# A fused perceiver layer: row scale ahead of head scales, sums ahead of outputs, gathering spread over two latent layers

## The chip, the cores and the metric

One Trainium2 chip (trn2), eight cores, one batch element of the eight on each; no core talks to another. A time is the device time of the slowest core in microseconds (us). The kernel before takes 91.38 us (median of 3 runs, 91.28 to 91.72). In the text TensorE is PE of the profile, VectorE is DVE, ScalarE is ACT, GpSimd is POOL and SyncE is SP.

## The reference, cut to what matters

For each of the 8 batch elements there are 64 query rows `x` of 256 features and a context of 1601 rows. Three blocks follow one another, each on a layer norm of its input and added to it:

```python
x = x + xattn(layernorm(x), ctx, ctx)        # 16 heads of 16, biases, softmax over 1601 keys
h = layernorm(x)                             # latent attention: two layers over the 64 rows
h = h + global_latent(rmsnorm(h, norm1_w))   # layer 0: keys and values through a latent of 64
h = h + local_gqa(rmsnorm(h, norm2_w))       # layer 1: window 64, so all causal pairs
x = x + h
x = x + ffn(layernorm(x))                    # one of 8 experts for each row, by the router
```

Both attention layers have 16 query heads and 4 key/value heads of 16. Queries and keys are turned (rope), and each head of each row is divided by its root mean square (`qk_norm`): these are the head scales. The `rmsnorm` in front of a layer divides each row by its root mean square: this is the row scale. The head norm would take the row scale out again, so the kernel leaves the row scale out of queries and keys (only the small constant `eps_h` of the head norm is corrected by it) and multiplies it onto the values alone. The softmax isn't shifted by a maximum here; its sums are made by matmuls with ones.

## The kernel before, in words

Five engines run their own instruction lists; every hand-over is a semaphore (`wait_ge` in front of the reader, `then_inc` on the writer), written out by hand. Up to about 60 us of the span the cross-attention runs: context split into high and low parts, keys, values, row maxima, scores, `probs`, weighted values, in the order of the list `ORDER`. The diff doesn't touch it. What follows is one chain of small steps on 64 rows, laid out as 128 partitions (two halves of the heads or features, 64 rows each):

- `project_out(0)`, `project_out(1)` (L575): output projection of the cross-attention; the second half waits for `o_n` of VectorE (L1007). `keep_clock(n)` (L424) issues n matmuls of 512 columns on constants into a bank that nobody reads, so that TensorE isn't idle while it waits.
- `h_t[0]` (L1059), then for each layer L: projections of queries and keys into `qk_ps` (L682), sums of squares of the rows into `ss_ps` (L638), values into `v_ps` (L682 again).
- ScalarE squares the queries and keys (L893; the tile `squares` lies over the buffer `raw` and has that name in the profile). VectorE sums the squares head by head into `ms_h` (L1071), makes `eps_h` from the row sums (L1074), and turns queries and keys (L1076 to L1079). ScalarE's helper `inv_sqrt` takes a logarithm (L799) and an exponential (L801): first `ln_h`, `r_h`, the head scales; then `log_u`, `scale`, the row scale. `v_bd` (L908, two instructions) is the values times the row scale, laid out block by block.
- VectorE multiplies the head scales onto the keys, `kn` (L1083), and the queries, `qn` (L1086).
- TensorE writes the causal mask into the score banks (L694), then transposes `kn` (L698) and `qn` (L701, L702). The first transpose waits for `kn_ready` and for `vone_ready`, the values. ScalarE copies the first two transposes into `kq_t` (L912), VectorE the third (L1089). Scores: L715.
- In layer 0 alone, ScalarE makes `a_scale` (L799, L801) from sums spread over all partitions; GpSimd makes from it `a_t` (L405) and `x1a_t` (L408), the layer norm of the row, and the row plus that norm, which the residual needs.
- ScalarE takes the exponential of the scores in two parts, `e_s` (L920, r = 0 and 1). `weigh_latent` (L733) has TensorE make, for each part, the sums (with `one_bd`) and the outputs (with `v_bd`). ScalarE makes `ol_log`, `ol_rec` from the sums (L924, L926), VectorE `ol_t` from both (L1092).
- Layer 0 projects `ol_t` back (L750) to `h_t[1]`; layer 1 adds its own projection (L665) to a bank `x2_ps` in which the whole of `x` after both layers is gathered: column of means (`gather_means`), `x1a_t` (`gather_residual`, L660), layer 0 (`gather_latent(0, e)`, L665), layer 1 (`gather_latent(1, e)`). All of this gathering stands in layer 1, in TensorE's waits.
- Router, experts, weights and output follow from 81 us on. The diff doesn't touch them.

Every DMA load is issued by SyncE at the start; the one store is at the end.

Of the kernel before, what the change touches and what calls it, by code (L numbers as in the profile page):

```python
# [13 lines left out]
ALU = mybir.AluOpType  # L14
ACT = mybir.ActivationFunctionType
AX = mybir.AxisListType

P = 128
CORES, NQ, D, T = 8, 64, 256, 1601
H, DH = 16, 16  # L20
# [10 lines left out]
DM = D + 1  # L31
# [98 lines left out]
def perceiver(nc, io):  # L130
    with ExitStack() as ctx:
# [8 lines left out]
        ident = const[:, C_IDENT:C_HEAD]  # L140
# [278 lines left out]
        def _(pe):  # L419
# [201 lines left out]
            project_out(0)  # L621
            pe.wait_ge(small_ready, 2)
            project_out(1)

# [23 lines left out]
            def gather_means():  # L648
                for i in range(4):
                    for tok in halves:  # L650
                        pe.matmul(x2_ps[tok, D:DM], o_n[:, i // 2, i % 2, :], wo_pad[:, i, D:DM], start=(i == 0), stop=False,
                                  skip_group_check=True)
                for part in (bv_wo_hi, bv_wo_lo):
                    pe.matmul(x2_ps[:, D:D + 2], ones[:], part[:, D:D + 2], start=False, stop=False, skip_group_check=True)

            def gather_residual():
                pe.wait_ge(x1a_ready, 1)
                for e in range(DC):
                    for tok in halves:
                        pe.matmul(x2_ps[tok, e * P:(e + 1) * P], x1a_t[:, e, :], ident, start=False, stop=False,  # L660
                                  skip_group_check=True)
# [7 lines left out]
            for L in range(2):  # L669
# [16 lines left out]
                if L == 0:  # L686
                    sum_squares_spread()
                    keep_clock(3, bank[7])
                else:
                    gather_means()  # L690
                    gather_residual()
                    pe.wait_ge(el_ready, 2)
# [10 lines left out]
                if L == 0:  # L703
                    keep_clock(2)
                else:
                    pe.wait_ge(wo_centred, 6)
                    gather_latent(0, 0)
                pe.wait_ge(qt_ready, n)
                pe.wait_ge(kt_ready, n)
                for r in range(2):  # L710
# [6 lines left out]
                    ins.then_inc(sl_full, 1)  # L717
                if L == 0:
                    keep_clock(1, bank[1])
                else:  # L720
                    gather_latent(0, 1)

# [17 lines left out]
                weigh_latent(0, sums)  # L740
                weigh_latent(0, outputs)
                pe.wait_ge(el_ready, 2 * L + 2)
                weigh_latent(1, sums)
                weigh_latent(1, outputs)
                keep_clock(2, bank[1])
                pe.wait_ge(olt_ready, n)
# [44 lines left out]
        def _(act):  # L791
# [96 lines left out]
            for L in range(2):  # L888
# [4 lines left out]
                act.activation(squares[:], qk_ps[:, 0:QKH], ACT.Square).then_inc(sq_ready, 1)  # L893
                act.wait_ge(ms_h_ready, n)
                act.wait_ge(eps_ready, n)
                inv_sqrt(r_h[:], ln_h[:], ms_h[:], r_h_ready, 1.0 / DH, eps_h[:, L:L + 1])
                act.wait_ge(ss_full, n)
                factor, at = ((1.0 + RMS_EPS) / D, 1) if L == 0 else (1.0 / D, 2)
                inv_sqrt(scale[:, L:L + 1], log_u[:, L:L + 1], ss_ps, scale_ready, factor, eps(at, P))
                act.wait_ge(scale_ready, n)  # L900
                act.wait_ge(v_lat_full, n)
# [8 lines left out]
                ins.then_inc(vone_ready, 1)  # L910
                act.wait_ge(k_turned, n)
                act.activation(kq_t[:, 0:2 * P], kt_ps, ACT.Copy).then_inc(kt_ready, 1)  # L912
                if L == 0:
                    act.wait_ge(sums_b_full, 1)
                    inv_sqrt(a_scale[:], a_log[:], sums_b_ps, a_scaled, 1.0 / D, eps(0, P))
                for r in range(2):
                    act.wait_ge(sl_full, 2 * L + r + 1)
                    if L and r == 0:
                        act.wait_ge(ol_full, L)
                    act.activation(e_s[:, GL * r:GL * (r + 1)],  # L920
                                   sl_ps[:, GL * r:GL * (r + 1), :], ACT.Exp, scale=DH ** -0.5).then_inc(el_ready, 1)
# [16 lines left out]
        def _(dve):  # L938
# [123 lines left out]
            for L in range(2):  # L1062
# [6 lines left out]
                sin = const[:, tab + DH:tab + 2 * DH].unsqueeze(1).to_broadcast([P, NH, DH])  # L1069
                dve.wait_ge(sq_ready, n)  # L1070
                dve.tensor_reduce(ms_h[:], heads(squares[:]), AX.X, ALU.add).then_inc(ms_h_ready, 1)  # L1071
                factor, add = ((1.0 + RMS_EPS) / D, RMS_EPS * LN_EPS) if L == 0 else (1.0 / D, RMS_EPS)
                dve.wait_ge(ss_full, n)
                dve.tensor_scalar(eps_h[:, L:L + 1], ss_ps, RMS_EPS * factor, RMS_EPS * add,  # L1074
                                  ALU.mult, ALU.add).then_inc(eps_ready, 1)
                dve.tensor_tensor(heads(t2[:])[:, :, 0::2], x[:, :, 1::2], sin[:, :, 0::2], ALU.mult)  # L1076
                dve.tensor_tensor(heads(t2[:])[:, :, 1::2], x[:, :, 0::2], sin[:, :, 1::2], ALU.mult)
# [136 lines left out]
```

## Time and profile before

| | |
|---|---|
| median of 3 runs | 91.38 us |
| the profiled execution | 91.43 us, of which its span 89.6 us |
| spans of the 8 cores | 88.9 to 89.6 us |
| busy in the span | PE 91%, ACT 47%, DVE 46%, POOL 42% |
| chain that ended last | PE 72%, DVE 10%, ACT 10%, issue 3%, POOL 1% |

The page is of core 4, one of the slowest. The span runs from the first to the last instruction of that core; the profiled execution's own time is 1.8 us more. PE's 91% includes the warming matmuls and the pipeline's modelled ends, so it isn't a measure of how full the engine is. Times in the timelines are from the start of the span; a row's length is that of the whole merged group where its count is above 1.

### The profile page before, as it was taken

What the parts mean: (1) busy time and instruction counts of PE and PEld (TensorE: products, weight loads), DVE (VectorE), ACT (ScalarE), POOL (GpSimd) and SP (SyncE); (2) the same over time, 40 slices, a digit from 0 to 9 for tenths busy, and PEclk for the clock granted to TensorE, in tenths of its full rate; (3) what the DMA queues carried; (4) which work ended last, traced back from release to release, by engine and by line L of the source; (5) the groups of instructions that cost most, each with busy time, mean ns of one, the idle gap of its engine ahead of it and who ended that gap; (6) DMA issues with size and microseconds to landing.
All of it is one profiled execution on the core that took longest, in us unless ns stands there. A gap on an engine that the chain in (4) does not pass through costs nothing.

```text
span 89.6 us, 2565 instructions; the slowest of 8 cores (88.9 to 89.6 us)
## 1 busy us (share of the span) xinstructions
PE 81.2 (91%) x1093; PEld 59.3 (66%) x1093; DVE 41.3 (46%) x97; ACT 41.9 (47%) x94; POOL 37.2 (42%) x60
## 2 busy tenths in 40 slices
PE   5999969899999999899999999998968897989980
PEld 1335937679797897777768788887744575535630
DVE  0226469877397685435552135005261135115941
ACT  5130564902533658886444664562267226424100
POOL 3130069599920003999989999600004000005000
PEclk9999999999999999999999999999999999999998
DMA  1959999999830000000000000000000000000001
GB/s 23 274 156 301 275 255 300 346 361 345 285 132 0 0 0 0 0 7 7 0 4 11 0 7 4 7 0 0 7 0 0 0 0 7 0 0 0 0 0 29
DMA packets 2987, 7.05 MB, mean 79 GB/s; under 512 B 280, under 2 KB 1568, under 8 KB 2848
## 3 DMA queue, kind: packets, MB, share of 16 engines
q1 hardware_dynamic: 2976, 6.90, 26.2%
q8 instruction: 8, 0.13, 0.6%
q14 instruction: 3, 0.02, 0.1%
HBM read 6.83 MB, written 0.07 MB: 77 GB/s over the span
## 4 chain that ended last, share of the span: by engine, by line
PE 72%; DVE 10%; ACT 10%; issue 3%; POOL 1%; DVEq 0%; ACTq 0%
PE banks L532 12%; PE banks L424 10%; PE banks L466 9%; PE banks L557 8%; PE banks L480 7%; DVE maxima L991 5%; PE banks L496 4%; PE banks L773 4%; PE banks L542 3%; PE banks L665 3%; PE banks L682 2%; PE banks L733 1%; PE banks L508 1%; POOL ctx_lo L325 1%; ACT v_bd L908 1%
## 5 line engine op out<-in xcount | busy, mean ns | idle before, releaser
L991 DVE TENSOR_REDUCE maxima<-banks 128x2 f32<-128x896 f32 (+2 forms) x16 | 15.3, 988 | 7.7 <-PE banks L496 7.7
L870 ACT ACTIVATE probs<-banks 128x1024 f32<-128x1024 f32 (+1 forms) x14 | 13.5, 963 | 7.6 <-PE banks L542 7.6
L823 ACT ACTIVATE k_hi<-banks,const 128x448 fp32r<-128x448 f32 (+2 forms) x8 | 4.8, 596 | 10.7 <-PE banks L466 10.7
L325 POOL TENSOR_TENSOR ctx_lo<-raw,ctx_hi 128x448 fp32r<-128x448 f32 (+2 forms) x6 | 6.0, 1020 | 8.5 <-ACT ctx_hi L808 8.5
L557 PE MATMUL banks<-probs,v 128*17 128x64 f32 (+1 forms) x416 | 8.3, 220 | 0.3 <-ACT probs L870 0.3
L424 PE MATMUL banks<-warm 128*128 128x512 bf16 x19 | 7.4, 565 | 1.0 <-DVE warm L951 1.0
L480 PE MATMUL banks<-w_hi,ctx_hi 128*128 128x256 f32 (+1 forms) x26 | 7.8, 301 | 0.0
L557 PEld LDWEIGHTS banks<-probs,v 128*17 128x17 f32 (+1 forms) x416 | 6.1, 97 | 2.2 <-issue 1.3
L480 PE MATMUL banks<-w_lo,ctx_hi 128*128 128x256 f32 (+1 forms) x26 | 7.3, 282 | 0.0
L480 PE MATMUL banks<-w_hi,ctx_lo 128*128 128x256 f32 (+1 forms) x26 | 7.2, 279 | 0.0
L978 DVE SCALAR_TENSOR_TENSOR k_lo<-banks,const,k_hi 128x448 fp32r<-128x448 f32 (+2 forms) x8 | 5.1, 632 | 4.0 <-ACT k_hi L823 4.0
L532 PE MATMUL banks<-qbd_hi,k_hi 64*128 64x256 f32 (+1 forms) x52 | 6.6, 324 | 0.0
L829 ACT ACTIVATE v<-banks 128x512 f32<-128x512 f32 (+1 forms) x7 | 4.0, 565 | 5.2 <-PE banks L480 5.1
L414 POOL TENSOR_SCALAR raw<-raw,mean_sum 64x128 f32<-64x128 f32 x2 | 1.2, 604 | 11.9 <-DVE mean_sum L1100 11.8
L424 PEld LDWEIGHTS banks<-warm 128*128 128x128 bf16 x19 | 2.4, 134 | 5.1 <-issue 3.9
L496 PE MATMUL banks<-k_hi,qbd_hi 32*128 32x448 f32 (+2 forms) x32 | 5.1, 439 | 0.4 <-DVE maxima L991 0.4
L542 PE MATMUL banks<-max_all,less 64*128 64x256 f32 (+1 forms) x52 | 5.5, 280 | 0.0
L532 PE MATMUL banks<-qbd_hi,k_lo 64*128 64x256 f32 (+1 forms) x52 | 5.4, 277 | 0.0
L532 PE MATMUL banks<-qbd_lo,k_hi 64*128 64x256 f32 (+1 forms) x52 | 5.4, 276 | 0.0
L480 PEld LDWEIGHTS banks<-w_hi,ctx_hi 128*128 128x128 f32 (+1 forms) x26 | 4.8, 183 | 0.9 <-issue 0.6
L466 PE MATMUL banks<-ctx_hi,w_hi 128*128 128x448 f32 (+2 forms) x16 | 4.7, 376 | 0.7 <-ACT ctx_hi L808 0.7
L424 PE MATMUL banks<-ident_b 128*128 128x512 bf16 x17 | 5.2, 382 | 0.0
(194 smaller groups left out, 169.5 us busy)
## 6 DMA issues: line engine op xcount, KB each, us to landing
ew<-expert_w_dram SPq DMA_DIRECT2D x1, 2048.0 KB, 16.4
raw<-ctx_t_dram SPq DMA_DIRECT2D x2, 448.0 KB, 7.8
wo_pad<-wo_dram SPq DMA_DIRECT2D x1, 512.0 KB, 11.3
raw<-ctx_t_dram SPq DMA_DIRECT2D x1, 449.0 KB, 10.3
lqkv<-l_wqkv_dram SPq DMA_DIRECT2D x1, 384.0 KB, 11.4
raw<-ctx_t_dram SPq DMA_DIRECT2D x1, 256.0 KB, 3.2
wk<-wk_dram SPq DMA_DIRECT2D x1, 256.0 KB, 5.7
wq<-wq_dram SPq DMA_DIRECT2D x1, 256.0 KB, 5.8
```

The costliest lines, as they stand in the source:

```text
L325: pool.tensor_tensor(ctx_lo[:, e, c], raw_part(n)[1][:, e], ctx_hi[:, e, c].bitcast(F32), ALU.subtract).then_inc((lo0_ready, lo1_ready)[e], 1)
L424: pe.matmul(idle, what[:], what[:].unsqueeze(1).to_broadcast([P, 4, P]), start=True, stop=True)
L466: ins = pe.matmul(out, w[:, e, c * P:(c + 1) * P], src[:, e, cols(n)], start=(j == 0 and e == 0), stop=(j == 2 and e == DC - 1))
L480: ins = pe.matmul(out, src[:, e, t * P:t * P + r], w[:, e, D:2 * D], start=(e == 0 and j == 0), stop=(e == DC - 1 and j == 2))
L496: ins = pe.matmul(max_banks(c, n, f)[:, g % 2, 0:width(n)], qbd_hi[at, c, 2 * g:2 * g + 2, :].rearrange("p h q -> p (h q)"), k_hi[at, c, c ...
L532: pe.matmul(place(t, h), k[at, c, t * P:t * P + rows(t)], q[at, c, h * HALF:(h + 1) * HALF].rearrange("p h q -> p (h q)"), start=(j == 0 a ...
L542: ins = pe.matmul(place(t, h), less[at, 0:rows(t)], max_all[at, c, h * HALF * NQ:(h + 1) * HALF * NQ], start=False, stop=True, skip_group_ ...
L557: ins = pe.matmul(o_ps[c][32 * g:32 * g + VW, j * NQ:(j + 1) * NQ], v[0:r, t, c * HC + hh, :], probs[s % PR][0:r, j, t % 2, g], start=(t = ...
L823: act.activation(k_hi[:, c, cols(n)], k_bank[(DC * n + c) % 2][:, 0:width(n)], ACT.Identity, bias=bk_col[:, c:c + 1]).then_inc(khi_ready, 1)
L870: act.activation(probs[s % PR][0:r, :, 0:n].rearrange("p h t i q -> p h t (i q)"), s_bank[0:r, s % SC * 2:s % SC * 2 + 2, 0:n * HALF * NQ] ...
L978: dve.scalar_tensor_tensor(k_lo[:, c, cols(n)], k_bank[(DC * n + c) % 2][:, 0:width(n)], bk_col[:, c:c + 1], k_hi[:, c, cols(n)].bitcast(F ...
L991: dve.tensor_reduce(maxima[:, c, 2 * f:2 * f + 2, n], max_banks(c, n, f)[:, :, 0:width(n, real=True)], AX.X, ALU.max).then_inc(m_taken, 1)
```

## The change

Five edits, all behind the cross-attention. ScalarE computes the row scale before the head scales, and VectorE makes `eps_h` before `ms_h`. ScalarE makes `a_scale` before it copies the turned keys. `weigh_latent` makes both parts' sums before both parts' outputs. The residual is gathered in layer 0, in place of two warming matmuls (so that it and no longer `gather_means` starts the bank), and `gather_latent(0, 0)` and `(0, 1)` each move one place forward in layer 1, the last of them replaced by one warming matmul. One warming matmul more stands ahead of `project_out(1)`.

```diff
             pe.wait_ge(small_ready, 2)
+            keep_clock(1)
             project_out(1)
...
-                        pe.matmul(x2_ps[tok, D:DM], o_n[:, i // 2, i % 2, :], wo_pad[:, i, D:DM], start=(i == 0), stop=False,
+                        pe.matmul(x2_ps[tok, D:DM], o_n[:, i // 2, i % 2, :], wo_pad[:, i, D:DM], start=False, stop=False,
...
-                        pe.matmul(x2_ps[tok, e * P:(e + 1) * P], x1a_t[:, e, :], ident, start=False, stop=False,
+                        pe.matmul(x2_ps[tok, e * P:(e + 1) * P], x1a_t[:, e, :], ident, start=(e == 0), stop=False,
...
                     gather_means()
-                    gather_residual()
+                    pe.wait_ge(wo_centred, 6)
+                    gather_latent(0, 0)
                     pe.wait_ge(el_ready, 2)
...
                 if L == 0:
                     keep_clock(2)
                 else:
-                    pe.wait_ge(wo_centred, 6)
-                    gather_latent(0, 0)
+                    gather_latent(0, 1)
...
-                if L == 0:
-                    keep_clock(1, bank[1])
-                else:
-                    gather_latent(0, 1)
+                keep_clock(1, bank[1])
...
                 weigh_latent(0, sums)
-                weigh_latent(0, outputs)
                 pe.wait_ge(el_ready, 2 * L + 2)
                 weigh_latent(1, sums)
-                weigh_latent(1, outputs)
-                keep_clock(2, bank[1])
+                for r in range(2):
+                    weigh_latent(r, outputs)
+                if L == 0:
+                    gather_residual()
+                else:
+                    keep_clock(2, bank[1])
                 pe.wait_ge(olt_ready, n)
...
-                act.wait_ge(ms_h_ready, n)
                 act.wait_ge(eps_ready, n)
-                inv_sqrt(r_h[:], ln_h[:], ms_h[:], r_h_ready, 1.0 / DH, eps_h[:, L:L + 1])
-                act.wait_ge(ss_full, n)
                 factor, at = ((1.0 + RMS_EPS) / D, 1) if L == 0 else (1.0 / D, 2)
                 inv_sqrt(scale[:, L:L + 1], log_u[:, L:L + 1], ss_ps, scale_ready, factor, eps(at, P))
+                act.wait_ge(ms_h_ready, n)
+                inv_sqrt(r_h[:], ln_h[:], ms_h[:], r_h_ready, 1.0 / DH, eps_h[:, L:L + 1])
                 act.wait_ge(scale_ready, n)
...
-                act.wait_ge(k_turned, n)
-                act.activation(kq_t[:, 0:2 * P], kt_ps, ACT.Copy).then_inc(kt_ready, 1)
                 if L == 0:
                     act.wait_ge(sums_b_full, 1)
                     inv_sqrt(a_scale[:], a_log[:], sums_b_ps, a_scaled, 1.0 / D, eps(0, P))
+                act.wait_ge(k_turned, n)
+                act.activation(kq_t[:, 0:2 * P], kt_ps, ACT.Copy).then_inc(kt_ready, 1)
...
-                dve.wait_ge(sq_ready, n)
-                dve.tensor_reduce(ms_h[:], heads(squares[:]), AX.X, ALU.add).then_inc(ms_h_ready, 1)
                 dve.wait_ge(ss_full, n)
                 dve.tensor_scalar(eps_h[:, L:L + 1], ss_ps, RMS_EPS * factor, RMS_EPS * add,
                                   ALU.mult, ALU.add).then_inc(eps_ready, 1)
+                dve.wait_ge(sq_ready, n)
+                dve.tensor_reduce(ms_h[:], heads(squares[:]), AX.X, ALU.add).then_inc(ms_h_ready, 1)
```

## Rows read from the trace of the kernel before

**Rows 1.** Timeline, TensorE, layer 1: start us, length us, engine, line, tile, count.

```profile
72.87 0.38 PE L638 MATMUL banks<-ones,sq_t 128*64 128x1 f32 x8
...
74.19 0.66 PE L660 MATMUL banks<-const,x1a_t 128*64 128x128 f32 x8
74.78 0.40 PE L694 MATMUL banks<-mask_b,ident_b 128*128 128x128 bf16 x4
75.68 0.30 PE L698 MATMUL banks<-const,kn 128*128 128x128 f32 x1 [0.50 <-ACT v_bd L908]
75.82 0.27 PE L701 MATMUL banks<-const,qn 128*128 128x128 f32 x1
...
76.13 0.65 PE L665 MATMUL banks<-wo_lat,ol_t 128*64 128x257 f32 x4
```

**Rows 2.** Timeline, VectorE, layer 1.

```profile
73.51 0.32 DVE L1071 TENSOR_REDUCE ms_h<-raw 128x10 f32<-128x160 f32 x1 [1.35 <-ACT raw L893]
73.75 0.15 DVE L1074 TENSOR_SCALAR eps_h<-banks 128x1 f32<-128x1 f32 x1
73.81 0.23 DVE L1076 TENSOR_TENSOR raw<-banks,const 128x80 f32<-128x80 f32 x1
...
74.82 0.23 DVE L1083 TENSOR_TENSOR kn<-raw,r_h 128x64 f32<-128x64 f32 x1
74.96 0.28 DVE L1086 TENSOR_TENSOR qn<-raw,r_h 128x128 f32<-128x128 f32 x1
```

**Rows 3.** Timeline, ScalarE, layer 1.

```profile
73.11 0.30 ACT L893 ACTIVATE raw<-banks 128x160 f32<-128x160 f32 x1 [0.60 <-PE banks L682]
73.99 0.30 ACT L799 ACTIVATE ln_h<-ms_h,eps_h 128x10 f32<-128x10 f32 x1 [0.58 <-DVE eps_h L1074]
74.33 0.21 ACT L801 ACTIVATE r_h<-ln_h 128x10 f32<-128x10 f32 x1
74.44 0.24 ACT L799 ACTIVATE log_u<-banks,const 128x1 f32<-128x1 f32 x1
74.72 0.20 ACT L801 ACTIVATE scale<-log_u 128x1 f32<-128x1 f32 x1
74.96 0.58 ACT L908 ACTIVATE v_bd<-banks,scale 64x32 f32<-64x32 f32 x2
```

**Rows 4.** Timeline, all engines, layer 0, from the values to the scores.

```profile
66.23 0.58 ACT L908 ACTIVATE v_bd<-banks,scale 64x32 f32<-64x32 f32 x2
...
67.40 0.38 ACT L912 ACTIVATE kq_t<-banks 128x256 f32<-128x256 f32 x1 [0.59 <-PE banks L701]
...
67.81 0.32 ACT L799 ACTIVATE a_log<-banks,const 128x64 f32<-128x64 f32 x1
...
67.92 0.48 PE L715 MATMUL banks<-kq_t 16*64 16x128 f32 x16
...
68.43 0.39 ACT L920 ACTIVATE e_s<-banks 128x256 f32<-128x256 f32 x1
```

**Rows 5.** Timeline, TensorE, layer 0: the last sums and the outputs ahead of them.

```profile
69.27 0.28 PE L733 MATMUL banks<-e_s,one_bd 128*32 128x128 f32 x2
69.28 0.31 PE L733 MATMUL banks<-e_s,v_bd 128*32 128x128 f32 x2
```

**Rows 6.** Timeline, all engines, layer 0, from the residual to the output projection.

```profile
69.03 0.46 POOL L408 TENSOR_TENSOR x1a_t<-h_t,a_t 128x128 f32<-128x128 f32 x1
...
69.66 0.28 ACT L924 ACTIVATE ol_log<-banks 128x128 f32<-128x128 f32 x1 [0.57 <-PE banks L733]
...
70.73 0.43 PE L750 MATMUL banks<-ol_t,wo_raw 128*128 128x64 f32 x2 [0.42 <-DVE ol_t L1092]
```

**Rows 7.** Timeline, all engines, output projection of the cross-attention.

```profile
62.03 1.08 PE L575 MATMUL banks<-o_n,wo_pad 128*128 128x64 f32 x8 [0.33 <-DVE o_n L1007]
```

**Rows 8.** Stretches: from:to, length, busy us of each engine, PEclk, DMA share, GB/s.

```profile
70.00:76.00 6.00, 5.04 (x69) 3.88 (x67) 2.25 (x10) 2.33 (x9) 0.00 (x0) 1.00 0.01 3
...
87.20:89.60 2.40, 0.05 (x2) 0.00 (x0) 0.29 (x1) 0.00 (x0) 0.00 (x0) 0.87 0.10 27
```

## The prediction, made before the changed kernel had run

> **What bounds the kernel now.** I read the chain that ended last first, and in it only the stretch after the cross-attention (60 to 87 us of the span), because the diff touches nothing earlier. There the chain hops between engines: no engine is full, each small instruction waits for the one before it. So I read the timelines of that stretch engine by engine and asked, at every hop, which wait ends last. Layer 1 is the clearer copy, and the same places recur in layer 0.
>
> In layer 1 TensorE starts the transpose of the keys (L698) at 75.68, after 0.50 us of idleness that ended with `v_bd` on ScalarE [rows 1]. The keys themselves, `kn` on VectorE, were done at 74.82 + 0.23 = 75.05 [rows 2]; `v_bd` at 74.96 + 0.58 = 75.54 [rows 3]. So the transpose waits half a microsecond for an operand that it doesn't read: the values, whose row scale ScalarE computes only behind the head scales (`ln_h`, `r_h`, then `log_u`, `scale`, then `v_bd`) [rows 3]. Ahead of that, ScalarE stands idle from the end of the squares (73.41) to `ln_h` (73.99), while VectorE makes `ms_h` and `eps_h` [rows 2, 3]. TensorE's own work, the mask matmuls, is over at 75.18 [rows 1]. The price of the present order is therefore readable, and the question is what comes last once it is changed.
>
> **Row scale first, layer 1.** New order on ScalarE: squares, `log_u`, `scale`, `ln_h`, `r_h`, `v_bd`. On VectorE `eps_h` moves ahead of `ms_h`.
> The sums that `eps_h` reads end at 72.87 + 0.38 = 73.25 [rows 1]. I give VectorE the 0.10 us that `ms_h` needs after the squares (73.41 to 73.51): `eps_h` runs 73.35 to 73.50, before `ms_h` can start, and so delays nothing [rows 2, 3]. `log_u` follows as `ln_h` now follows `eps_h`, by 0.09 (73.90 to 73.99): 73.59. `scale` 0.28 later: 73.87. `ln_h` needs `ms_h` (73.83 + 0.09 = 73.92) and ScalarE, which takes the next instruction 0.11 after such a short one (74.33 to 74.44): 73.98, so 0.01 earlier than now. The two scale steps have gone into ScalarE's idle time. `r_h` 0.34 later: 74.32; `v_bd` 0.11 behind it: 74.43, over at 75.01; L698 0.14 after that, as now: 75.15. Gain 0.53 us.
> If `v_bd` doesn't overlap `r_h`, it starts at 74.32 + 0.21 + 0.02 = 74.55, and the gain is 0.41. The rows show both cases: `log_u` starts 0.10 before `r_h` ends, the two `v_bd` take 0.58 with no such overlap [rows 3]. I take the overlap, since the neighbours are the same there. The Trainium skill (ScalarE: Activation LUTs, What ACT_TABLE_LOAD costs) states that back-to-back ACTIVATEs overlap by about 93 ns; by that rule the gain would be the 0.53, the `v_bd` pair in this trace differs from it.
>
> What is late next? VectorE's train after `ms_h` loses `eps_h` from its middle and starts at 73.75 instead of 73.81, 0.06 earlier: `kn` is ready at 74.99, `qn` at 74.96 + 0.28 - 0.06 = 75.18 [rows 2]. `kn` lets L698 go at 74.99 + 0.14 = 75.13. `qn` lets the next transpose (L701) go at 75.18 + 0.14 = 75.32 at worst, 0.50 before its present 75.82; a hand-over of 0.05 would make it 0.59. So three things, `v_bd`, `qn` and the end of the mask matmuls, come together between 75.1 and 75.3. I take 0.53, range 0.35 to 0.60.
>
> **The same in layer 0** has the same distances, but there `a_log` and `a_scale` move ahead of the copy `kq_t`. Now `kq_t` starts 67.40 - 66.81 = 0.59 after `v_bd` ends, in which TensorE turns the keys; the pair takes 68.43 - 67.81 = 0.62, plus 0.02 to start [rows 4]. So it fills that idle time and overruns it by 0.05. Its old place gives back little: `e_s` started at 68.43 behind the pair, but the scores it reads (L715) ended at 67.92 + 0.48 = 68.40, so 0.03 at most [rows 4]. I take 0.53 - 0.05 = 0.48, range 0.30 to 0.60.
>
> **Sums ahead of outputs**, both layers. `ol_log` needs the last sums only. Their matmuls end at 69.55, those of the outputs queued ahead of them at 69.59 [rows 5]; `ol_log` starts at 69.66 [rows 6], 0.11 after the first and 0.07 after the second. Without the outputs in front I take the second half of the sums about 0.03 earlier, since nothing interleaves with it, and ScalarE following its own operand by 0.07 to 0.09: 0.06 per layer, 0.12 in all; ends 0 (the sums are bound by the second half of `e_s` and the order is nothing to them) and 0.10 per layer. The outputs get late instead, but `ol_t` needs them only together with `ol_rec`, some 0.7 us later: L750 starts at 70.73 [rows 6].
> The Trainium skill (TensorE: Matmul & The Clock Gate, The mechanism) states that matmuls end in the order of the program, which would put the sums' signal behind the outputs' end; by that the term is 0.07 or more per layer, by the matmuls' ends alone 0.03.
>
> **Gathering.** The 8 residual matmuls (0.66 us) leave layer 1 and `gather_latent(0, 0)` takes their place with 0.65 [rows 1]: nothing. In layer 0 they replace two warming matmuls between the outputs and L750. They wait for `x1a_t`, which GpSimd finished at 69.03 + 0.46 = 69.49 [rows 6] and finishes some 1.5 us earlier with `a_scale` moved; they then run about 69.1 to 69.8 in the new time, and L750 comes at about 70.2: hidden, at nothing, with 0.4 to spare. If that cover were gone, up to 0.66. `gather_latent(0, 1)` moves from behind the scores to in front of them, where `gather_latent(0, 0)` was: same size, same place. No DMA moves, and nothing on SyncE's queue; GpSimd only starts its pair earlier, after a long idle stretch.
>
> **One warming matmul more**, before `project_out(1)`. The second half of the projection starts at 62.03, after 0.33 us of idleness that `o_n` of VectorE ends [rows 7]. The added matmul falls in that time. It costs nothing if it is over by then, up to 0.10 if TensorE is still in it; and it takes over the wait for the mask copies that now stands on the first projection matmul, so that this has one wait less (up to 0.08 gained). I take a gain of 0.03.
>
> **The sum.** 0.53 + 0.48 + 0.12 + 0.03 = 1.16 us less on the profiled execution's 91.43 (span 89.6 and 1.8 around it, which stays): 90.27. The median of the runs shown is 91.38, 0.05 lower: 90.2.
>
> **Rivals.**
> (a) Half the gain: ScalarE's pair isn't hidden, because `ln_h` gets its turn late or nothing overlaps, and `qn` follows `r_h`. Each layer then keeps about 0.25: 0.50 + 0.12 + 0.03 = 0.65, so 90.7. For it: `ln_h` is forecast only 0.01 earlier than now, with no slack. Against: the idle stretch of 0.58 before it.
> (b) No gain: the transposes were held by `kn` or by TensorE's own queue, and `v_bd` merely coincided. Then only 0.06 per layer and the sums remain, at most 0.25: 91.1. Against: 0.50 us lie between the end of the mask matmuls and L698, and `kn` ended 0.63 before it [rows 1, 2].
> (c) Slower: TensorE's clock. The granted clock is 1.00, its 2.4 GHz, in 70 to 76, with 5.04 us busy of 6, and falls (mean 0.87) only behind the last matmul [rows 8]. The change takes two wide warming matmuls out of layer 0 and puts narrow ones there. If the clock fell to its 1.2 GHz in that place and stayed there through layer 1, those 5 us of matmuls would take up to twice as long; at half of that, 2.5 us, the time is 92.7. It decides from where the loss passes 1.16 us, a mean clock of about 0.81 over that stretch. Against: TensorE was busy 84% of it and has less idle time afterwards. The Trainium skill (TensorE: Matmul & The Clock Gate, What's actually happening) has the gate fall back to 1.2 GHz when the engine is idle; the trace agrees only behind the end.
>
> **How the numbers follow.** Forecast 0.75, (a) 0.13, (b) 0.08, (c) 0.04. A measurement of this kernel can tell about 0.5%, 0.46 us, from no change. Forecast and (a) are faster; (b) is the same. Faster 0.88, same 0.08, slower 0.04. The terms' ends sum to 0.35 + 0.30 + 0 - 0.10 = 0.55 and 0.60 + 0.60 + 0.20 + 0.08 = 1.48, that is 90.8 and 89.9; I widen by 0.1 on both sides: 89.8 to 90.9, which holds the forecast and (a).
>
> **What would show it.** Right: `v_bd` directly behind `r_h` on ScalarE, L698 about 0.5 us sooner after the squares in both layers, and `kq_t` in layer 0 directly behind `a_scale`; `ol_log` 0.05 us sooner after `e_s`; L575 at the same distance from `o_n`. Wrong: an idle L698 that still ends with `v_bd`, an `ln_h` more than 0.6 us behind the squares' end, L750 ended by TensorE's own residual, or a granted clock under 1.00 before the end.

## The result and the profile after

The changed kernel takes 90.09 us (median of 4 runs, 89.96 to 90.58), beside 91.39 (4 runs, 91.28 to 91.72) for the one before: a ratio of 0.986, 95% interval 0.982 to 0.991. The forecast was 90.2, from 89.8 to 90.9. Its profiled execution took 90.2 with a span of 88.3 (core 2; the eight cores 87.4 to 88.3). One execution is left out of all the times below: the fifth of **e9** (97.61 us), in which the four cores of one die were granted 0.83 to 0.86 of TensorE's clock on average, and those of the other 1.00.

A single time of this kernel moves by 0.4 to 0.6 us from run to run, as much as a whole term of the sum. So the terms are read from distances in the traces: the start of an event less the start of the second half of the output projection (the L575 that waits for `o_n`), the median of the eight cores. Up to the copy of the gathered x the cores agree within 0.04 us, and what two kernels have in common agrees within about 0.002. Worked out like that from the timelines of all eight cores, in us:

| from | to | before | after | change | forecast |
|---|---|---|---|---|---|
| end of weighted values | second half of L575 | 1.367 | 1.276 | -0.091 | |
| second half of L575 | `h_t[0]` | 1.114 | 1.142 | +0.029 | together -0.03 |
| `h_t[0]` | first transpose, layer 0 | 3.805 | 3.227 | -0.578 | -0.48 with `a_scale` |
| first transpose | `e_s`, layer 0 | 1.478 | 1.480 | +0.002 | in the line above |
| `e_s` | `ol_log`, layer 0 | 1.229 | 1.171 | -0.058 | -0.06 |
| `ol_log` | `h_t[1]` | 2.208 | 2.209 | 0 | 0 |
| `h_t[1]` | first transpose, layer 1 | 3.808 | 3.226 | -0.582 | -0.53 |
| first transpose | `e_s`, layer 1 | 1.549 | 1.548 | 0 | 0 |
| `e_s` | `ol_log`, layer 1 | 1.229 | 1.171 | -0.058 | -0.06 |
| `ol_log` | copy of the gathered x | 2.205 | 2.204 | 0 | 0 |

The sum is -1.34 us, against 1.16 forecast; the medians of the runs differ by 1.30. The page's chain of work that ended last, by engine (before: PE 72%, DVE 10%, ACT 10%):

```profile
PE 79%; DVE 8%; ACT 6%; issue 2%; POOL 1%; DVEq 0%
```

ScalarE has lost four points: what it did in the two waits is no longer on the chain. Timeline of the changed kernel, layer 1, ScalarE, to set beside [rows 3] (start us, length us, engine, line, operation, tile, count, idle time before and what ended it; the code has moved down by a line or two):

```profile
72.37 0.30 ACT L894 ACTIVATE raw<-banks 128x160 f32<-128x160 f32 x1 [0.60 <-PE banks L683]
72.82 0.26 ACT L800 ACTIVATE log_u<-banks,const 128x1 f32<-128x1 f32 x1
73.11 0.20 ACT L802 ACTIVATE scale<-log_u 128x1 f32<-128x1 f32 x1
73.22 0.29 ACT L800 ACTIVATE ln_h<-ms_h,eps_h 128x10 f32<-128x10 f32 x1
73.54 0.21 ACT L802 ACTIVATE r_h<-ln_h 128x10 f32<-128x10 f32 x1
73.66 0.56 ACT L908 ACTIVATE v_bd<-banks,scale 64x32 f32<-64x32 f32 x2
```

`log_u` and `scale` stand in the time in which ScalarE idled before; `ln_h` starts 0.55 behind the end of the squares (72.67), where it was 0.58 [rows 3], and `v_bd` follows `r_h` by 0.12 instead of 0.63. VectorE and TensorE of the same stretch, beside [rows 2] and [rows 1]:

```profile
72.62 0.16 DVE L1072 TENSOR_SCALAR eps_h<-banks 128x1 f32<-128x1 f32 x1 [1.20 <-PE banks L639]
72.71 0.32 DVE L1075 TENSOR_REDUCE ms_h<-raw 128x10 f32<-128x160 f32 x1
...
73.95 0.22 DVE L1083 TENSOR_TENSOR kn<-raw,r_h 128x64 f32<-128x64 f32 x1
74.09 0.28 DVE L1086 TENSOR_TENSOR qn<-raw,r_h 128x128 f32<-128x128 f32 x1
```

```profile
73.45 0.65 PE L666 MATMUL banks<-wo_lat,ol_t 128*64 128x257 f32 x4
74.04 0.40 PE L696 MATMUL banks<-mask_b,ident_b 128*128 128x128 bf16 x4
74.36 0.30 PE L700 MATMUL banks<-const,kn 128*128 128x128 f32 x1
74.50 0.27 PE L703 MATMUL banks<-const,qn 128*128 128x128 f32 x1
```

The first transpose (L700) starts 0.14 behind the end of `v_bd` (74.22), as before, but half a microsecond earlier: there is no idle time left in front of it. `kn` ends at 74.17, `qn` at 74.37, the mask matmuls at 74.44: all four come together, as the forecast had it. Layer 0, ScalarE, beside [rows 4]:

```profile
65.56 0.56 ACT L908 ACTIVATE v_bd<-banks,scale 64x32 f32<-64x32 f32 x2
66.15 0.31 ACT L800 ACTIVATE a_log<-banks,const 128x64 f32<-128x64 f32 x1
66.50 0.26 ACT L802 ACTIVATE a_scale<-a_log 128x64 f32<-128x64 f32 x1
66.72 0.38 ACT L915 ACTIVATE kq_t<-banks 128x256 f32<-128x256 f32 x1
```

`kq_t` starts 0.04 before the end of `a_scale` (66.76), so the pair holds ScalarE for 0.57 us (66.15 to 66.72), not for the 0.62 + 0.02 that the forecast counted; `kq_t` comes 0.60 behind the end of `v_bd` (66.12), where it was 0.59 [rows 4]. The sums and the output projection of layer 0, all engines, beside [rows 5] and [rows 6]:

```profile
68.60 0.28 PE L731 MATMUL banks<-e_s,one_bd 128*32 128x128 f32 x2
...
68.61 0.48 PE L731 MATMUL banks<-e_s,v_bd 128*32 128x128 f32 x6
68.92 0.28 ACT L924 ACTIVATE ol_log<-banks 128x128 f32<-128x128 f32 x1 [0.51 <-PE banks L731]
...
69.03 0.66 PE L661 MATMUL banks<-const,x1a_t 128*64 128x128 f32 x8
...
69.99 1.10 PE L751 MATMUL banks<-ol_t,wo_raw 128*128 128x64 f32 x8 [0.31 <-DVE ol_t L1092]
```

`ol_log` starts 0.04 behind the end of the sums (68.88) while the outputs run until 69.09; before it was 0.11 behind the sums and 0.07 behind the outputs. The sums themselves come no sooner: in both kernels they end 1.124 us behind the start of `e_s` (median of the eight cores). The residual (L661) ends at 69.69, and L751 still waits for `ol_t`. The granted clock, in the stretch of [rows 8]:

```profile
70.00:76.00 6.00, 5.96 (x84) 4.18 (x84) 2.27 (x10) 2.41 (x10) 0.00 (x0) 1.00 0.01 3
```

### The profile page after: what moved, and what is told of

Its sections match the earlier page's. It is cut to its first block, busy times and chain, and to the rows that moved or that the text cites. A ratio compares the mean times of both kernels' runs of the same rounds, so it can differ in the third digit from the quotient of the medians.

```text
span 88.3 us, 2562 instructions; the slowest of 8 cores (87.4 to 88.3 us)
## 1 busy us (share of the span) xinstructions
PE 81.2 (92%) x1093; PEld 59.3 (67%) x1093; DVE 41.3 (47%) x97; ACT 41.6 (47%) x94; POOL 37.1 (42%) x60
## 4 chain that ended last, share of the span: by engine, by line
PE 79%; DVE 8%; ACT 6%; issue 2%; POOL 1%; DVEq 0%
PE banks L532 12%; PE banks L424 11%; PE banks L466 9%; PE banks L557 8%; PE banks L480 7%; DVE maxima L991 5%; PE banks L496 4%; PE banks L774 4%; PE banks L542 3%; PE banks L666 3%; PE banks L575 2%; PE banks L683 2%; PE banks L508 2%; PE banks L731 1%; POOL ctx_lo L325 1%
```

## The experiments

The theory: each layer's first transpose was held by the values, and these by the order on ScalarE; the new order is worth 1.1 of the 1.3 us, the sums 0.12, the rest is small. The rivals: half the gain, because ScalarE's new pair isn't hidden; the gain from another of the five edits; and, for what might have gone wrong, TensorE's clock.

### Each edit alone or undone

**e1_row_scale**: the kernel before with the new order of row and head scales on ScalarE and VectorE alone; `a_scale` stays behind `kq_t`.

```diff
-                act.wait_ge(ms_h_ready, n)
                 act.wait_ge(eps_ready, n)
-                inv_sqrt(r_h[:], ln_h[:], ms_h[:], r_h_ready, 1.0 / DH, eps_h[:, L:L + 1])
-                act.wait_ge(ss_full, n)
...
                 inv_sqrt(scale[:, L:L + 1], log_u[:, L:L + 1], ss_ps, scale_ready, factor, eps(at, P))
+                act.wait_ge(ms_h_ready, n)
+                inv_sqrt(r_h[:], ln_h[:], ms_h[:], r_h_ready, 1.0 / DH, eps_h[:, L:L + 1])
...
-                dve.wait_ge(sq_ready, n)
-                dve.tensor_reduce(ms_h[:], heads(squares[:]), AX.X, ALU.add).then_inc(ms_h_ready, 1)
...
                                   ALU.mult, ALU.add).then_inc(eps_ready, 1)
+                dve.wait_ge(sq_ready, n)
+                dve.tensor_reduce(ms_h[:], heads(squares[:]), AX.X, ALU.add).then_inc(ms_h_ready, 1)
```

> The kernel before with the new order of row scale and head scales alone (ScalarE and VectorE). Theory: the transposes of the keys waited for the values, so each layer is 0.58 us shorter from h_t to the transposes; 1.16 us in all, 90.2 us against 91.4. Rival (the gain comes mainly from the emptier TensorE list, gathering and warming): under 0.4 us, above 91.0.

90.23 us (90.19 to 90.27, 4 runs; ratio 0.988, interval 0.986 to 0.990), and 1.159 us less up to the copy of the gathered x: 0.579 from layer 0, 0.580 from layer 1. Almost nine tenths of the gain are this one reordering.

**e2_scalar_alone**: of that diff only the part of ScalarE (the lines with `act` and `inv_sqrt`); VectorE makes `ms_h` ahead of `eps_h` as before.

> The kernel before with the new order on ScalarE alone; VectorE still makes ms_h ahead of eps_h. Theory: log_u can start only where eps_h ends, so the row scale is no longer hidden in ScalarE's idle time: ln_h about 0.39 us later than before, and qn with it; the transposes come only some 0.1 us earlier in each layer than before, 91.1 us. Rival (VectorE's part doesn't matter): 0.5 us or more earlier in each layer, 90.3.

By the trace 0.20 us less in each layer, 0.40 in all; its one time, 90.51, is too coarse for this. The timeline of layer 1, ScalarE, then `eps_h` of VectorE:

```profile
72.35 0.30 ACT L893 ACTIVATE raw<-banks 128x160 f32<-128x160 f32 x1 [0.60 <-PE banks L682]
73.17 0.26 ACT L799 ACTIVATE log_u<-banks,const 128x1 f32<-128x1 f32 x1 [0.52 <-DVE eps_h L1073]
...
73.58 0.29 ACT L799 ACTIVATE ln_h<-ms_h,eps_h 128x10 f32<-128x10 f32 x1
...
72.99 0.15 DVE L1073 TENSOR_SCALAR eps_h<-banks 128x1 f32<-128x1 f32 x1
```

ScalarE idles for 0.52 us until `eps_h` ends at 73.14, and the head scales come 0.34 late. So half of the edit gives a third of its gain; moving `eps_h`, an instruction of 0.15 us, is worth the other 0.38 in each layer. The expected size was half of that measured: `log_u` starts 0.03 behind `eps_h`, not 0.09, a first sight of the cheaper hand-over below, as `log_u` has one wait where `ln_h` had two.

**e3_all_but_row_scale**: the changed kernel with e1's diff taken back, all else as changed.

> The changed kernel with the old order of row scale and head scales put back on ScalarE and VectorE; a_scale, sums, gathering and the warming matmul stay changed. Theory: 0.06 us at the output projection and 0.06 in each layer from e_s to ol_log are left, 0.18 us less than before: 91.2. In layer 0 kq_t waits for a_scale by some 0.05. Rival (the rest carries the gain): 90.5 or less.

One time of 90.94; by the trace 0.174 less than before, as expected: some 0.12 of it from the sums and 0.06 from around the output projection. The 0.05 that `kq_t` was expected to lose to `a_scale` isn't seen: from the first transpose to `e_s` it is 1.478 in layer 0, as before.

**e4_outputs_between**: the changed kernel with the outputs of the first part between the sums again.

```diff
                 weigh_latent(0, sums)
+                weigh_latent(0, outputs)
                 pe.wait_ge(el_ready, 2 * L + 2)
                 weigh_latent(1, sums)
-                for r in range(2):
-                    weigh_latent(r, outputs)
+                weigh_latent(1, outputs)
```

> The changed kernel with each part's outputs again between the sums. Theory: from the start of e_s to ol_log 1.23 us in place of 1.17 in both layers, 0.12 us in all, 90.2. Rival (ol_log is bound by the second part of e_s, the order is nothing): 1.17 stays.

From `e_s` to `ol_log` it is 1.229 us again in both layers, and 0.118 is lost up to the copy of the gathered x. (Its one time, 90.88, holds 2.8 us outside the span, where there were 1.8 to 1.9 in the profiled executions before and after; the term can't be read from it.) The sums are worth what the forecast said.

**e5_a_scale_back** and **e7_gather_back**: the changed kernel with `a_scale` behind `kq_t` again, and with the gathering in its old places.

```diff
+                act.wait_ge(k_turned, n)
+                act.activation(kq_t[:, 0:2 * P], kt_ps, ACT.Copy).then_inc(kt_ready, 1)
                 if L == 0:
...
-                act.wait_ge(k_turned, n)
-                act.activation(kq_t[:, 0:2 * P], kt_ps, ACT.Copy).then_inc(kt_ready, 1)
```

```diff
-                    pe.wait_ge(wo_centred, 6)
-                    gather_latent(0, 0)
+                    gather_residual()
...
-                    gather_latent(0, 1)
+                    pe.wait_ge(wo_centred, 6)
+                    gather_latent(0, 0)
...
-                keep_clock(1, bank[1])
+                if L == 0:
+                    keep_clock(1, bank[1])
+                else:
+                    gather_latent(0, 1)
...
-                if L == 0:
-                    gather_residual()
-                else:
-                    keep_clock(2, bank[1])
+                keep_clock(2, bank[1])
```

> The changed kernel with a_scale again behind the copy kq_t. Theory: the pair fills ScalarE's wait for the scores as well as it fills the wait for the transposes, so the start of e_s after the transposes moves by under 0.03 us: 90.1. Rival (before, a_scale stood on the chain that ended last): e_s up to 0.3 us later, 90.4.

> The changed kernel with the whole gathering again in layer 1 and the two warming matmuls again in layer 0. Theory: every distance on the chain stays within 0.02 us, since the gathering stands in waits that other engines end: 90.1. Rival: with the transposes earlier, the gathering in front of them is late in layer 1, by up to 0.2 us, 90.3.

90.06 and 90.14. With `a_scale` back `e_s` starts at 5.850 against 5.849, with the gathering back every distance stays within 0.002. Neither edit gives or costs anything that can be read.

### The output projection: the warming matmul or the wait

**e6_wait_early_no_warm**: the changed kernel without the added warming matmul, the wait for the mask copies ahead of `project_out(0)`.

```diff
+            pe.wait_ge(small_ready, 2)
             project_out(0)
-            pe.wait_ge(small_ready, 2)
-            keep_clock(1)
             project_out(1)
```

> The changed kernel without the added warming matmul; the wait for the mask copies, which that matmul took over, stands ahead of the first half of the projection. Theory: the second half of the projection started 0.09 us sooner after o_n because its first matmul has one wait in place of two, so it stays at 0.055 us after o_n, and h_t comes 0.03 sooner after it, as before: 90.0 to 90.1. Rival (the warming matmul brought it): it goes back to 0.145, 90.2.

From the end of `o_n` to L575 it stays at 0.055 us (before 0.146). The matmul has no part in that gain: what counts is that the instruction that waits for `o_n` has no second wait ahead of this one. But `h_t[0]` comes 1.142 behind L575 as in the changed kernel, where 1.113 was expected. The weight load of L575 (PEld in the profile), the first instruction behind the wait, explains it. It starts 0.115 behind the end of `o_n` before, and 0.053 here and in the changed kernel; from it to `h_t[0]` it is 1.144 in all three. So the projection doesn't take longer: of the 0.09, 0.06 is a shorter way from `o_n` to `h_t[0]`, and 0.03 is only where the first matmul stands behind its weight load (0.031 before, 0.002 now). The one time is 90.51, with 2.2 us of it outside the span.

**e10_wait_twice**: the changed kernel with the wait for the mask copies, long fulfilled, repeated behind the warming matmul.

```diff
             keep_clock(1)
+            pe.wait_ge(small_ready, 2)
             project_out(1)
```

> The changed kernel with the long fulfilled wait for the mask copies a second time, between the warming matmul and the wait for o_n. Theory: the first matmul of the second half again carries two waits, the late one behind: it starts 0.14 us after o_n, as before the change, in place of 0.055. Rival (a fulfilled wait costs nothing): 0.055 stays.

The distance is back at 0.147, `h_t[0]` at 1.113, and the weight load starts 0.116 behind `o_n` (one time, 90.22). **e8** below, which has the wait and no matmul, stands at 0.147 too. Timeline of all engines, and that of the changed kernel, each with the row of the weight load from a second view:

```profile
61.55 0.38 PE L424 MATMUL banks<-ident_b 128*128 128x512 bf16 x1
61.67 0.36 DVE L1008 TENSOR_TENSOR o_n<-banks,o_rec 128x64 f32<-128x64 f32 x2
...
62.05 0.52 PE L575 MATMUL banks<-o_n,wo_pad 128*128 128x64 f32 x3
...
62.02 0.30 PEld L575 LDWEIGHTS banks<-o_n,wo_pad 128*128 128x128 f32 x2 [0.42 <-issue]
```

```profile
61.50 0.38 PE L424 MATMUL banks<-ident_b 128*128 128x512 bf16 x1
61.62 0.35 DVE L1007 TENSOR_TENSOR o_n<-banks,o_rec 128x64 f32<-128x64 f32 x2
...
61.90 0.32 PE L575 MATMUL banks<-o_n,wo_pad 128*128 128x64 f32 x1
...
61.90 0.19 PEld L575 LDWEIGHTS banks<-o_n,wo_pad 128*128 128x128 f32 x1 [0.36 <-DVE o_n L1007]
```

From the start of `o_n` to L575 it is 0.38 us in the one and 0.28 in the other, both with the same matmul in front. (The row of `o_n` merges two instructions, of which L575 waits for the first.) The profile also shows what the second wait is. L573 is the line in `project_out` that waits for `o_n`; by itself it has one row in **e10** (and in the kernel before), an instruction of 51 ns on TensorE's sequencer (the q of PEldq), and none in the changed kernel:

```profile
L573 PEldq EVENT_SEMAPHORE  x1: 51/51/51, 61.9 to 61.9; - x1
```

So of two waits the one named first is carried by the weight load, and the other, here the late one, is an instruction of its own ahead of it. A wait that is always fulfilled, named ahead of one that comes late, costs the chain 0.06 us in this place (0.116 against 0.053), or 0.09 if one measures to the first matmul.

### Waits in another order

**e9_late_wait_first**: the changed kernel with the semaphore that comes late named first in seven places of the code, no wait more or less (four of them are shown).

```diff
                 keep_clock(2)
...
+                pe.wait_ge(ht_ready, n)
...
-                pe.wait_ge(ht_ready, n)
...
-                pe.wait_ge(kn_ready, n)
                 pe.wait_ge(vone_ready, n)
+                pe.wait_ge(kn_ready, n)
...
-                dve.wait_ge(ol_full, n)
                 dve.wait_ge(rec_ready, n)
+                dve.wait_ge(ol_full, n)
```

> The changed kernel with the waits in front of eight instructions in another order and nothing else: the semaphore that comes last is named first, so that the instruction itself carries it and the early ones stand ahead of it. Theory (a second wait that comes late costs 0.06 to 0.09 us): per layer 0.07 less from h_t to the projection, 0.04 at the transposes, 0.08 from e_s to the sums, 0.06 from ol_rec to ol_t; 0.07 at the router, 0.06 at the last addition; 0.6 us in all, 89.5 against 90.1. Rival (the output projection's 0.09 was something else): within 0.1 us of the changed kernel.

In the trace it saves 0.315 us up to the copy of the gathered x, and 0.48 up to the end: 0.08 in each layer from `h_t` to the squares, 0.07 from `ol_log` to `ol_t`, 0.16 behind the copy. At the transposes it saves 0.04, of which `e_s` keeps 0.01. From `e_s` to `ol_log` it saves nothing, where 0.08 was expected. The sums of the first part do follow `e_s` by 0.053 instead of 0.145; but the last sums need the second part of `e_s`, and end 0.466 behind the end of that with either order. The times, 90.17 to 90.50 (4 runs; ratio 0.989, interval 0.987 to 0.991), show none of it: 2.4 to 2.8 us of every run lie outside the span. What takes them there isn't known.

**e11_keys_own_bank**: e9 with the turned keys in the bank of the sums, so that the first transpose needn't wait for `v_bd`.

```diff
-        att_t_ps, sums_ps, ol_ps, kt_ps = bank[1], bank[2][:, P:2 * P], bank[3][:, 0:P], bank[2][:, 2 * P:4 * P]
+        att_t_ps, sums_ps, ol_ps, kt_ps = bank[1], bank[2][:, P:2 * P], bank[3][:, 0:P], bank[3][:, 2 * P:4 * P]
...
-                pe.wait_ge(vone_ready, n)
                 pe.wait_ge(kn_ready, n)
...
-                    keep_clock(2)
+                    pe.wait_ge(vone_ready, 1)
+                    keep_clock(2, bank[2])
```

> The kernel with the waits reordered, and the transposed keys and queries in the bank of the row sums in place of the bank of the values, so that the transposes no longer wait for the values; two warming matmuls of layer 0 go to the values' bank. Theory: the transposes follow kn and qn alone, 0.1 us sooner for the first and 0.05 for the second in each layer than in the changed kernel; 0.03 to 0.05 a layer beyond the reordered waits, 89.4. Rival (something else holds the transposes, such as the mask matmuls in layer 1): no difference to the reordered waits.

89.52 us (89.33 to 89.58, 4 runs; ratio 0.980, interval 0.979 to 0.982): the fastest kernel of the study (its interval just touches that of the changed kernel), with 1.8 us outside its span of 87.7. But up to the copy it is at 17.059 against e9's 17.063: what it has over the changed kernel is e9's order of waits, and the 0.03 to 0.05 expected in each layer isn't there. The timeline of layer 0, all engines, of e9 and then of e11:

```profile
65.70 0.28 DVE L1086 TENSOR_TENSOR qn<-raw,r_h 128x128 f32<-128x128 f32 x1
...
65.93 0.30 PE L700 MATMUL banks<-const,kn 128*128 128x128 f32 x1
66.07 0.30 PE L703 MATMUL banks<-const,qn 128*128 128x128 f32 x1
...
66.41 0.39 ACT L915 ACTIVATE kq_t<-banks 128x256 f32<-128x256 f32 x1
```

```profile
65.86 0.28 DVE L1086 TENSOR_TENSOR qn<-raw,r_h 128x128 f32<-128x128 f32 x1
66.00 0.14 PEld L699 LDWEIGHTS banks<-const,kn 128*128 128x128 f32 x1 [0.18 <-DVE kn L1083]
66.00 0.33 PE L699 MATMUL banks<-const,kn 128*128 128x128 f32 x1
...
66.20 0.33 PE L702 MATMUL banks<-const,qn 128*128 128x128 f32 x1
...
66.57 0.38 ACT L915 ACTIVATE kq_t<-banks 128x256 f32<-128x256 f32 x1
```

The first transpose now waits for `kn` and starts 0.14 behind the start of `qn` instead of 0.23. But the second, which needs `qn` itself, stays 0.34 behind it (e9: 0.37), and `kq_t` 0.71 in both. With `v_bd` gone from the wait `qn` is late next, as far as these rows show, and nothing is gained; what takes the last 0.03 between the second transpose and `kq_t` isn't settled.

### The clock

**e8_no_warming**: the changed kernel without any of its 17 warming matmuls from the output projection on: every `keep_clock(n)` there becomes this.

```diff
-                keep_clock(2)
+                keep_clock(0)
```

> The changed kernel without any warming matmul from the output projection on (17 of 512 columns left out; the mask copies' wait stays). Theory: the granted clock stays at 1.00 up to the end by the other matmuls, and none of the warming matmuls is on the chain: within 0.1 us of the changed kernel, 90.1. Rival (the clock hangs on them): the granted clock falls under 1.00 in the latent layers and the stretch from the projection to the gathered x grows by 1 us or more, 91.5 to 93.

98.68 us (2 runs, 98.66 and 98.71): the expectation that other matmuls would hold the clock fell, and the rival's 91.5 to 93 was too low. Cores of this run (span, mean granted clock), and stretches of core 1, then of core 0 (from:to, length, busy us of PE, PEld, DVE, ACT and POOL, granted clock, DMA share, GB/s):

```profile
core 0: 87.8 us, clock 1.000
core 1: 96.9 us, clock 0.870
...
core 6: 87.5 us, clock 1.000
```

```profile
66.00:67.00 1.00, 0.52 (x3) 0.31 (x3) 0.46 (x3) 0.94 (x4) 0.15 (x1) 1.00 0.00 0
67.00:68.00 1.00, 0.48 (x16) 0.27 (x16) 0.14 (x1) 0.35 (x2) 0.76 (x2) 1.00 0.00 0
68.00:68.50 0.50, 0.20 (x6) 0.22 (x7) 0.00 (x0) 0.43 (x2) 0.00 (x0) 0.86 0.00 0
68.50:69.00 0.50, 0.50 (x14) 0.48 (x12) 0.00 (x0) 0.00 (x0) 0.00 (x0) 0.50 0.00 0
```

```profile
67.00:68.00 1.00, 0.45 (x23) 0.21 (x10) 0.00 (x0) 0.66 (x2) 0.32 (x1) 1.00 0.00 0
...
68.50:69.00 0.50, 0.50 (x10) 0.42 (x8) 0.00 (x0) 0.47 (x2) 0.00 (x0) 1.00 0.00 0
```

Six of eight cores fall from 1.00 (2.4 GHz) to 0.50 (1.2 GHz) between 67 and 68.5 us, in layer 0, with TensorE half busy until then. Cores 0 and 6 run the same program with the same gaps and keep 1.00. In the other execution core 4 alone keeps it, so it isn't bound to a core; what decides which core falls isn't known. Cores 0 and 6 also show what the warming costs: from `h_t[0]` to the copy of the gathered x they take 16.23 us, the changed kernel 16.24. So the warming takes nothing of the chain that can be read, and its absence lengthens the span by 8 to 9 us where the clock falls. The Trainium skill (TensorE: Matmul & The Clock Gate, What's actually happening) has the gate fall back when the engine is idle; in these rows it falls while the engine is busy about half of the time. The same page (A second HAM failure mode: psum-queue depth-cycling) tells of a kernel whose clock goes back and forth between the two levels because of short idle times between groups of matmuls. The rows have the short idle times, but not the back and forth: core 1 stays at 0.50 from 68.5 to 88 us.

**e12_layer0_unwarmed**: the changed kernel without the 8 warming matmuls of layer 0 alone.

```diff
-                keep_clock(2)
+                keep_clock(2 * L)
...
-                    keep_clock(3, bank[7])
...
-                if L == 0:
-                    keep_clock(2)
-                else:
+                if L == 1:
...
-                keep_clock(1, bank[1])
+                keep_clock(L, bank[1])
```

> The changed kernel without the 8 warming matmuls that layer 0 still has; those of the projection, of layer 1 and behind it stay (it leaves out no part of the result). Theory, from the run without any warming: the granted clock falls to 0.5 in the second half of layer 0 on most cores, some 6 us after the projection, and what stays of the warming in layer 1 doesn't bring it back before the experts: 95 us or more, h_t[1] up to 1.4 us later. Rival (the warming outside layer 0 is enough): clock 1.00 on all cores and 90.1.

96.17 us (95.95 to 96.26, 3 runs). In the profiled execution cores 2, 3 and 7 keep the clock and end at 87.5 to 87.7; the other five, on both dies, lose it, and their spans are 90.0 to 94.2. In the other two a single core keeps it, core 1 in one and core 7 in the other. The changed kernel, in its four executions, has no core whose mean clock is under 0.99. Stretches of core 4, then of core 0:

```profile
67.00:68.00 1.00, 0.48 (x16) 0.23 (x16) 0.00 (x0) 0.49 (x2) 0.49 (x2) 0.97 0.00 0
68.00:69.00 1.00, 0.97 (x16) 0.82 (x16) 0.00 (x0) 0.26 (x2) 0.00 (x0) 0.50 0.00 0
```

```profile
69.00:74.00 5.00, 5.00 (x32) 3.72 (x33) 0.58 (x2) 0.47 (x2) 0.00 (x0) 0.50 0.00 0
74.00:80.00 6.00, 5.39 (x84) 3.17 (x86) 2.25 (x10) 3.26 (x12) 0.00 (x0) 1.00 0.01 3
```

The five cores fall between 66 and 68 us, in the middle of layer 0. That is ahead of the place that rival (c) named, where the residual took the place of two warming matmuls (69 us). A fall in layer 0 was expected. That core 0 gets 2.4 GHz back at 74, after 5.00 us in which TensorE was busy without a break (two of layer 1's warming matmuls are in them), was not; core 4 stays at 1.2 GHz up to 85. Whether fewer than these 8 matmuls would do wasn't tried.

## Why the prediction was right, and where its steps were off

- **Row scale.** Right in mechanism in both layers: `v_bd` was what the transpose waited for, the two scale steps vanished into ScalarE's idle time (e1), and `eps_h` had to move with them (e2). Layer 1 was sized at 0.53 and measured 0.58. About half of the missing 0.05 stands in the first link of that sum: `log_u` was put 0.09 behind `eps_h`, as `ln_h` was, and came 0.04 behind it (72.78 to 72.82), so `ln_h` had its turn sooner. `ln_h` had two waits then, and the late one has a row of its own in the profile (L895), as in **e10**; `log_u` has one. The rest: `r_h` came 0.02 sooner behind `ln_h`, and the two `v_bd` took 0.56 instead of 0.58. "If `v_bd` doesn't overlap `r_h`" didn't come about: it starts 0.12 behind it.
- **The step that missed: `a_scale` in layer 0.** It was charged 0.05 of overrun, and it overran by nothing (0.578 in layer 0, 0.582 in layer 1; e5: no difference). Its 0.62 runs from the start of `a_log` to that of `e_s` [rows 4], which isn't when ScalarE was free. The pair itself takes 0.60, and the next instruction starts 0.04 before its end, an overlap that the prediction used for `v_bd` behind `r_h` and forgot here.
- **Sums: the size right, its make-up wrong.** 0.058 per layer for 0.06, undone by e4. Half of it was to come from sums that end 0.03 sooner; they end 1.124 behind the start of `e_s` as before, because the second part of `e_s` holds them. All of the gain lies between their end and `ol_log`: 0.105 before, 0.046 now. That `ol_log` was released by the outputs queued ahead of the last sums, and now by the sums, fits e4, but what releases it isn't in the rows. The Trainium skill (TensorE: Matmul & The Clock Gate, The mechanism) states that matmuls end in the order of the program; the trace fits, with a start 0.07 behind the outputs before and 0.04 behind the sums now. By that rule alone the gain would be the 0.04 by which the outputs ended behind the sums; the other 0.02 stays open.
- **The warming matmul, missed in its size and place.** 0.062 for 0.03. "L575 at the same distance from `o_n`" was wrong: 0.146 became 0.055. The prediction's second thought, one wait less, was the cause (e6, e10); its bound of 0.08 for that had no row beside it, and 0.06 was measured.
- **Gathering.** Nothing, as forecast (e7).
- **Rivals.** (a) and (b) are refuted by e1. (c) didn't happen: the clock is 1.00 on all cores from 60 to 86 us. But its price was far too low. It was worked out as 2.5 us; without the warming matmuls of layer 0 the kernel loses 6 us, and 8.6 without any, because a core that has fallen can stay at 1.2 GHz for long (e12's core 4 from 68 to 85). The chance of 0.04 for it rested on "busy 84%" in layer 1, while the place of the fall is layer 0, where e8 and e12 show no such margin.

The errors go the same way, to too small a gain (1.16 for 1.34 by the trace): each hand-over was priced by the one of the kernel before, and those with one wait less (`log_u`, L575) were 0.06 cheaper.

Open: 0.02 of the gain at the sums; the 2.4 to 2.8 us outside the span of e9; why some cores keep the clock in e8 and e12 and others don't. Not tried: `log_u` waits for `eps_h`, though it reads only the row sums, as `eps_h` does.

## What to carry to other kernels

Where an engine idles in front of a long serial helper, look in its own list for work whose operands are already there; and move with it whatever produces those operands on the other engine, as half of the move gave a third of the gain. An instruction that waits for an operand that it doesn't read (here a transpose of keys that waited for the values) shows in the timeline as idle time ended by a tile that isn't in its operands. Where a single change is worth less than the scatter of the runs, undo it alone and compare distances between two events of the trace.

## What the runs showed of the hardware

- The order in which an instruction's waits are named counts. The wait named first is carried by the instruction, a second one is an instruction of its own (51 ns on TensorE, e10). A fulfilled wait named ahead of a late one costs 0.06 us (e10: a weight load 0.116 behind its operand against 0.053). Putting the late one first gained 0.07 to 0.08 at the projections and at `ol_t` (e9), 0.04 at the transposes, and nothing at the sums, which another wait holds.
- TensorE's granted clock can part between cores that run the same program: in the profiled execution of e8 two cores kept 1.00 and six went to 0.50, in that of e12 three and five, and in other executions other cores. Eight matmuls on constants, which cost the chain nothing that can be read, made the difference between e12 and the changed kernel.
- The time outside the span isn't a constant of a program: 1.7 to 2.8 us in these runs.
